# Gathered keys transposed by pairs of groups, queries held on both partition halves, eight buffers for rectified index scores

**Profile.** How to read it: one execution, slowest core, us unless ns; L and a number is a source line. 1 busy time by engine, 2 the same in 40 slices (tenths; PEclk the granted TensorE clock), 3 DMA queues, 4 the chain that set the end, 5 groups by cost and what they waited for, 6 DMA issues and landing times. The chain is left out here.

```text
span 1229.3 us, 26828 instructions
## 1 busy us (share of the span) xinstructions
PE 1120.5 (91%) x8622; PEld 900.4 (73%) x8622; DVE 1018.5 (83%) x2024; ACT 695.1 (57%) x1773; POOL 568.5 (46%) x953
## 2 busy tenths in 40 slices
PE   5999999999867989798998998989878999999998
PEld 4788888888544668587777776868756888888886
DVE  7799999999678686988887889884237899999998
ACT  5655555555445556656566665565756555555554
POOL 4233333332254646765567677476724233332331
PEclk9999999999766689899999999999977999999999
DMA  2577667767021111110111111011001677767764
GB/s 55 113 149 155 147 144 156 149 141 159 1 48 38 38 39 38 36 38 6 39 39 39 36 40 39 5 39 39 4 12 28 143 142 158 153 142 151 155 145 93
DMA packets 87482, 101.12 MB, mean 82 GB/s; under 512 B 57760, under 2 KB 71264, under 8 KB 79456
## 3 DMA queue, kind: packets, MB, share of 16 engines
q1 hardware_dynamic: 86336, 99.41, 37.0%
q10 hardware_dynamic: 1056, 0.52, 0.2%
HBM read 97.40 MB, written 2.51 MB: 81 GB/s over the span
## 5 line engine op out<-in xcount | busy, mean ns | idle before, releaser
L355 ACT ACTIVATE silu_f<-bank 128x512 f32<-128x512 f32 x264 | 158.1, 599 | 242.2 <-PE bank L528 240.8
L245 POOL CAST whi_f<-raw_f 128x256 fp32r<-128x256 f32 (+1 forms) x132 | 77.6, 588 | 357.9 <-issue 264.4
L526 PE MATMUL bank<-xhi_f,whi_f 128*128 128x512 f32 x528 | 210.0, 398 | 6.0 <-DVE act_f L446 4.6
L528 PE MATMUL bank<-xhi_f,wlo_f 128*128 128x512 f32 x528 | 209.5, 397 | 0.0
L527 PE MATMUL bank<-xlo_f,whi_f 128*128 128x512 f32 x528 | 208.2, 394 | 0.0
L466 DVE TENSOR_TENSOR alo_f<-act_f,ahi_f 128x512 fp32r<-128x512 f32 x264 | 197.4, 748 | 0.4
L461 DVE TENSOR_TENSOR act_f<-gated_f,mask_f 128x512 f32<-128x512 f32 x256 | 182.6, 713 | 17.6 <-DVE gated_f L449 5.9
L449 DVE TENSOR_TENSOR gated_f<-silu_f,bank 128x512 f32<-128x512 f32 x256 | 174.6, 682 | 14.6 <-PE bank L528 10.7
L364 ACT ACTIVATE ahi_f<-act_f 128x512 fp32r<-128x512 f32 x264 | 165.1, 625 | 12.9 <-DVE act_f L446 6.1
L1206 DVE TENSOR_SCALAR hot<-idxb,keyno 128x1024 f16<-128x1024 f16 x256 | 154.4, 647 | 0.0
L930 POOL TENSOR_TENSOR P<-P,small 128x416 f32<-128x416 f32 (+1 forms) x64 | 56.9, 889 | 183.8 <-DVE small L1230 181.5
(11 more groups left out here) (187 smaller groups left out, 2057.9 us busy)
## 6 DMA issues: line engine op xcount, KB each, us to landing
mask_f<-mask_dram_f SPq DMA_DIRECT2D x124, 512.0 KB, 5.7
idxb<-idx_dram SPq DMA_DIRECT2D x60, 256.0 KB, 3.7
raw_f<-n_ffn_expert_gate_k_dram SPq DMA_DIRECT2D x64, 64.0 KB, 5.8
raw_f<-in_ffn_expert_up_k_dram SPq DMA_DIRECT2D x64, 64.0 KB, 5.5
raw_f<-n_ffn_expert_down_k_dram SPq DMA_DIRECT2D x64, 64.0 KB, 5.2
cwin<-cpad SPq DMA_DIRECT2D x80, 16.0 KB, 1.8
mask_dram_f<-weightT_f SPq DMA_DIRECT2D x4, 256.0 KB, 3.1
out_dram<-xs SPq DMA_DIRECT2D x4, 256.0 KB, 2.7
```

The source lines that it names most:

```text
L355: act_e.activation(silu[m % 2][:, :], gate_ps[m % 2][:, :], ACT.Silu).then_inc(silu_done, 1)
L526: pe.matmul(out, whi[slot][:, i, :], hi, start=first, stop=False)
L528: return pe.matmul(out, wlo[slot][:, i, :], hi, start=False, stop=last)
```

**Starting point.**

| | before |
|---|---|
| median of 3 runs | 1231.36 us (1227.01 to 1232.15) |
| the profiled execution's own time | 1231.1 us |
| its span | 1229.3 us |
| mean granted TensorE clock | 0.937 |
| TensorE matmul busy | 1120.5 us, 91% |
| TensorE weight load busy | 900.4 us, 73% |
| VectorE busy | 1018.5 us, 83% |
| ScalarE busy | 695.1 us, 57% |
| GpSimd busy | 568.5 us, 46% |

**Task.**

```python
c_kv = x @ W_dkv
q_i = (x @ idx_wq).reshape(B_, L_, N_IDX_HEAD, D_HEAD)      # 4 index heads of 64
s_i = relu(einsum('bthd,bsd->bths', q_i, x @ idx_wk))
I = einsum('bths,h->bts', s_i, idx_w)                       # local 64 keys +inf, later keys -inf
_, idx = top_k(I, 96)
key_c, value = (c_kv @ W_uk)[bi, idx], (c_kv @ W_uv)[bi, idx]
kr_sel = (x @ W_kr)[bi, idx]
key_r = _pope(kr_sel, angles_k)                             # softplus and rotation
scores = (einsum(q_c, k_c) + einsum(query_r, key_r)) * scale
out = einsum(softmax(scores), value) @ W_out
```

**Modification.** A chunk of gathered keys has eight groups of 64 columns. Before, each group is transposed by itself onto 64 partitions, in two banks of four. Now two neighbouring groups are transposed as one 128 x 128 block, so that even groups lie on partitions 0 to 63 and odd ones on 64 to 127, in one bank, and GT is 128 partitions with half the columns. The score matmuls of odd groups need their queries on partitions 64 to 127 as well: ScalarE copies the first 64 rows of the transposed queries there, into QT_odd, ahead of its copy to QT. The rectified index scores get eight buffers where they had two.

```diff
@@ -715,7 +715,7 @@
             if i >= 0 and p >= 1:
                 a_tasks.append(("PT", i, p - 1))
             for tile, chunk in turned(i, p):
-                a_tasks += [("GT", tile, 2 * chunk + g) for g in range(2)]
+                a_tasks.append(("GT", tile, chunk))
     a_tasks.append(("ctx", NT - 1, PAIRS_B - 1))
     v_tasks.append(("out", NT - 1))
     return tuple({k: u for u, k in enumerate(tasks)} for tasks in (a_tasks, v_tasks, c_tasks))
@@ -786,7 +786,7 @@
         key3 = spare(5, 0, 1536).rearrange("p (n d) -> p n d", d=96)
         turn = [spare(5, 1536 + 128 * k, 1664 + 128 * k).rearrange("p (n d) -> p n d", d=Q4) for k in range(4)]
         idxb = sb("idxb", [128, 128 * FAR], FP16)
-        relu = [sb(f"relu{i}", [128, 512], F32) for i in range(2)]
+        relu = [sb(f"relu{i}", [128, 512], F32) for i in range(2 * IDX_HEADS)]
         score = [sb(f"score{i}", [128, L], F32) for i in range(2)]
         best = sb("best", [128, 4, 8], F32)
         which = sb("which", [128, 4, 8], mybir.dt.uint16)
@@ -796,10 +796,11 @@
         muq = [sb(f"muq{i}", [128, HEADS, R], F32) for i in range(2)]
         QI = sb("QI", [128, IDX_HEADS // 2, 128], F32)
         CQT = sb("CQT", [CQ, 128], F32)
-        GT = sb("GT", [64, GROUPS * 128], F32)
+        GT = sb("GT", [128, GROUPS // 2 * 128], F32)
         QN = [sb(f"QN{i}", [128, HEADS, 96], F32) for i in range(2)]
         qsoft = sb("qsoft", [128, HEADS, R], F32)
         QT = sb("QT", [96, 128, HEADS], F32)
+        QT_odd = sb("QT_odd", [128, 128, HEADS], F32)
         P = [sb(f"P{i}", [128, 2, SPAN], F32) for i in range(2)]
         small = [sb(f"small{i}", [128, 4, 2], F32) for i in range(2)]
         PT = [sb(f"PT{i}", [128, 4, 128], F32) for i in range(2)]
@@ -976,9 +977,9 @@
                 for s, (lo, hi) in enumerate(halves(i)):
                     for h in range(IDX_HEADS):
                         k = step[0]
-                        if k >= 2:
-                            act.wait_ge(added, k - 1)
-                        empty(("score", i, s, h), relu[k % 2][:, 0:hi - lo], ring(("score", i, s, h))[:, 0:hi - lo],
+                        if k >= len(relu):
+                            act.wait_ge(added, k - len(relu) + 1)
+                        empty(("score", i, s, h), relu[k % len(relu)][:, 0:hi - lo], ring(("score", i, s, h))[:, 0:hi - lo],
                               ACT.Relu)
                         step[0] += 1
 
@@ -1139,14 +1140,15 @@
                         for h in range(2):
 
                             key = ("QT", n, h)
+                            act.wait_ge(a_filled, A_AT[key] + 1)
+                            act.activation(QT_odd[64:128, :, 4 * h:4 * h + 4],
+                                           ring(key)[0:64, :].rearrange("c (h t) -> c t h", h=4), ACT.Copy)
                             empty(key, QT[:, :, 4 * h:4 * h + 4],
                                   ring(key)[0:96, :].rearrange("c (h t) -> c t h", h=4))
                     if i >= 0 and p >= 1:
                         weights_out(i, p - 1)
                     for tile, chunk in turned(i, p):
-                        for q in (2 * chunk, 2 * chunk + 1):
-
-                            empty(("GT", tile, q), GT[:, q * 512:(q + 1) * 512], ring(("GT", tile, q))[0:64, :])
+                        empty(("GT", tile, chunk), GT[:, chunk * 512:(chunk + 1) * 512], ring(("GT", tile, chunk))[:, :])
             context_out(NT - 1, PAIRS_B - 1)
 
         @blk.vector
@@ -1169,7 +1171,7 @@
                     for h in range(IDX_HEADS):
                         k = step[0]
                         dve.wait_ge(a_emptied, A_AT[("score", i, s, h)] + 1)
-                        r = relu[k % 2][:, 0:hi - lo]
+                        r = relu[k % len(relu)][:, 0:hi - lo]
                         if h == 0:
                             ins = dve.tensor_scalar(I[:, lo:hi], r, idxw[:, 0:1], None, ALU.mult)
                         else:
@@ -1333,18 +1335,20 @@
                 w = SPAN if far else HEAD_KEYS
                 b, tile = place(i)
 
-                o = ra(("S", i, p), ("GT", i, 2 * p + 1) if p >= 2 else ("QT", i, 1))
+                o = ra(("S", i, p), ("GT", i, p) if p >= 2 else ("QT", i, 1))
                 for k in range(2):
                     blk_no = 2 * p + k
-                    q = QT[:, blk_no * BLK:(blk_no + 1) * BLK, :].rearrange("c t h -> c (t h)")
+                    q, q_odd = (s[:, blk_no * BLK:(blk_no + 1) * BLK, :].rearrange("c t h -> c (t h)")
+                                for s in (QT, QT_odd))
                     if far:
                         lo = 128 * tile + BLK * blk_no
                         pe.matmul(o[:, k * w:(k + 1) * w], identb, smask[:, :], start=True, stop=False)
                         pe.matmul(o[:, k * w:k * w + WIN], q, keyT[:, b, lo:lo + WIN], start=False, stop=False)
                         for g in range(4):
-                            at = (4 * blk_no + g) * 128
+                            at = (2 * blk_no + g // 2) * 128
+                            rows = slice(64 * (g % 2), 64 * (g % 2) + 64)
                             last = pe.matmul(o[32 * g:32 * g + 32, k * w + WIN:(k + 1) * w],
-                                             q[0:64, 32 * g:32 * g + 32], GT[:, at:at + 128],
+                                             (q_odd if g % 2 else q)[rows, 32 * g:32 * g + 32], GT[rows, at:at + 128],
                                              start=False, stop=True)
                     else:
                         last = pe.matmul(o[:, k * w:(k + 1) * w], q, keyT[:, b, 64:64 + w], start=True, stop=True)
@@ -1380,11 +1384,11 @@
 
             def gathered_turned(n, p):
                 pe.wait_ge(g_rotated, C_AT[(n, p)] + 1)
-                for g in range(2):
-                    o = ra(("GT", n, 2 * p + g))
-                    for k in range(4):
-                        last = pe.transpose(o[0:64, 128 * k:128 * k + 128], G[n % 2][:, 8 * p + 4 * g + k, :], ident)
-                    last.then_inc(a_filled, 1)
+                o = ra(("GT", n, p))
+                for k in range(4):
+                    pair = G[n % 2][:, 8 * p + 2 * k:8 * p + 2 * k + 2, :].rearrange("p g d -> p (g d)")
+                    last = pe.transpose(o[:, 128 * k:128 * k + 128], pair, ident)
+                last.then_inc(a_filled, 1)
 
             def attend(i, p):
                 u = PAIRS_B * i + p
```

**Predicted.** The prediction took TensorE as the fullest engine in attention, with VectorE near its limit. 22 + 6 - 9 = 19 us on TensorE, at about 80% 15 us, gave 1231 - 15 = 1216 us, between 1202 and 1230.

**Outcome.**

| | before | after |
|---|---|---|
| median | 1231.36 us | 1225.12 us (14 runs, 1216.5 to 1228.35) |
| profiled execution's own time | 1231.1 us | 1226.71 us |
| its span | 1229.3 us | 1224.9 us |
| mean granted TensorE clock | 0.937 | 0.933 |
| TensorE matmul busy | 1120.5 us | 1097.3 us |

What follows compares the result with a forecast made beforehand.

Steps and rivals of the forecast that it cites:

- TensorE is the fullest engine, so its saved time shortens the stage at about 80%: Attention stage: TensorE busy 46.9 of 50 us, VectorE close behind; 19 us saved on TensorE counts as 15 us.
- the 22 us worked out from the weight loads: Gathered-key transposes on TensorE: four full-width loads (0.52 us) replace eight 64-wide (0.88 us), 60 chunks x 0.36 = 22 us.
- Eight buffers are worth 6 us, since part of the 17.6 us of waits returns: Index-score weight loads: most of their 17.6 us wait goes, part returns as waits for GpSimd and VectorE; 6 us counted.
- The copies cost half of 1.1 us in each tile, 9 us: Odd-query copies ahead of each tile's first score matmuls: up to 1.1 us per tile, half charged, 9 us for 16 tiles.
- strongest way to the other side: Attention tiles: copies land in full, 18 us, freed TensorE time becomes VectorE and GpSimd waits; about 1238 us; slower given 0.06.
- The sum: TensorE in attention: 22 + 6 - 9 = 19 us saved, at about 80% 15 us, so 1231 - 15 = 1216 us.

**Why the prediction had the direction right and a gain more than twice too large.**

The main cause of the measured 6 us gain is that two large effects nearly cancel. Eight buffers for the rectified index scores, put alone into the kernel before, took it from 1230.9 to 1195.9 us, 35 us. The copies of the queries onto the other partition half, placed ahead of each tile's scores, cost 28 us: without them the changed kernel took 1197.3 us instead of 1225.1, and 1196.5 us with as many copies placed behind the next evictions, where no score waits for them (both kernels multiply by the odd queries of another tile, so they measure a cost and are no kernels to use). The paired transposes, the part that the forecast rested on, gave nothing: with them alone the kernel took 1229.4 us, a ratio of 0.9993 (0.9978 to 1.0009).

VectorE shows it most plainly. Its work is the same in all of these kernels, 1018 to 1022 us, so what changes the time is what it waits. In the attention its waits for scores, gathered keys and rectified scores add up to 112 us before, 77 us with the buffers alone, 109 us with the pairs alone, and again 112 us with the whole change; in each profiled execution they account for the change of the span within 5 us.

The forecast was 1216 us, and its steps went so:

- *TensorE is the fullest engine, so its saved time shortens the stage at about 80%.* Wrong, and the step that failed first. TensorE was busy 24.5 us less with the pairs alone, very near the 22 us worked out from the weight loads, but the time stayed. TensorE was the fullest by share, yet what came next waited for others: in one tile with the pairs alone the shorter transposes of gathered keys were over at 442.72 us, ScalarE had copied the queries only at 443.51, and the first scores waited 0.84 us for them, where in the same tile before they had followed the transposes at once. The saving turned into waits for such copies, up from 1.8 to 5.9 us from 500 to 850 us, into waits for GpSimd's division, up from 10.1 to 16.6 us, and into a granted clock of 0.92 instead of 0.96.
- *Eight buffers are worth 6 us, since part of the 17.6 us of waits returns.* The direction was right, the size six times too small. The wait was counted as TensorE time, one by one. It was a link in a loop of three engines: VectorE frees a buffer only after its one-hot work, ScalarE can't rectify, TensorE can't go on to the query transposes, and the scores that VectorE needs right after its additions come late. In one tile ScalarE waited 4.92 us, TensorE 4.72 us, and VectorE, the engine at the other end, 3.23 us for the scores, with the query transposes at 1.94 instead of 1.08 us after TensorE's idle time. With the buffers VectorE's wait is gone and the tile's stretch went from 16.3 to 13.0 us.
- *The copies cost half of 1.1 us in each tile, 9 us.* The mechanism was right, the price three times too small. The whole is charged and more: two copies of 0.59 us in 16 tiles are 19 us, and 23 to 28 us were measured. The forecast's strongest way to the other side had both the copies in full, at 18 us, and TensorE's saving lost in waits, which is what happened; its 1238 us don't follow from these terms (1231 + 18 is 1249, or 1243 with the 6 us of the buffers), and it missed for want of the buffers' 35 us. The copies stand where TensorE waits for ScalarE (1.63 us in one tile) and VectorE for TensorE (2.11 us). The clock was lower as well (0.93 against 0.96 from 500 to 850 us with the copies later); how the 28 us split between the wait and the clock was not isolated. At nearly the same mean clock, 0.942 with the copies and 0.941 without, the fastest run with them took 1216.5 us and the slowest without 1200.2, so 16 us remain; the other 12 go along with a lower clock, be it their cause or their effect.
- *The sum.* -35 + 28 + 0 is -7 us, and -6 us was measured. The 28 us were themselves measured on the changed kernel; what this sum tests is that pairs and buffers without copies (1197.3 us) take what the buffers alone take (1195.9 us). The parts forecast, -6, +9 and -22, gave a sum of the right sign by luck, as the errors ran against each other.

The Trainium skill, in "Perfetto Trace Analysis", section "Identifying the Most-Contended Engine", says that the busy share of matmuls is no good measure of how close TensorE is to its limit, and to judge it by the floating-point work it does and the busy share of its weight loads, beside the occupancy of the others. This trace agrees: by weight loads TensorE stood at 73% before and VectorE at 83%, and taking 24.5 us of matmul busy time away moved nothing. Its section "Optimization Strategy" adds that a gap repeated on the engine that should be saturated can mean too few buffers for the next tile. That agrees with VectorE's repeated waits for the scores, 60.4 us before and 41.0 us with six more buffers.

**What to carry to other kernels.**

Where engines work down fixed lists and hold each other by buffers, price a wait by the whole loop it closes: follow it until it comes back to the fullest engine, and ask what that engine waits for. A copy set between two engines' hand-overs can cost all of its length in every round, however idle its own engine is: here 19 us of copies on an engine busy 57% of the time cost 23 to 28 us. Where nothing in the round waited for them, as many copies cost nothing. This kernel needs them in the same round, though, and whether another order of the four copies would make them cheaper there was not tried. Compare kernels by the waits of an engine whose work the change leaves alone; they say more than the busy time of the fullest one. When a change bundles parts, look for the part that breaks a loop, and try each alone: here one of three gave everything.

**What the hardware showed that was not expected.**

TensorE's granted clock went along with how busy TensorE was: from 500 to 850 us it was 0.92 with 308 us busy (the pairs alone), 0.96 with 315 us (before) and 0.98 with 329 us (the buffers alone). With less TensorE work and no gain in time (the pairs alone) the granted clock fell to between 0.928 and 0.935, where the runs of before beside it had 0.935 to 0.945, and with the buffers alone it rose to 0.948 to 0.958. In one tile before, TensorE idled 4.72 us; then the granted clock was 0.50, which is 1.2 GHz, and eight query transposes took 1.94 us, against 1.08 us with the buffers alone, without that wait and at a granted clock of 1.00, 2.4 GHz. The buffers alone left TensorE the same instructions and still cut its busy time from 1120.5 to 1098.0 us. The Trainium skill, in "TensorE: Matmul & The Clock Gate", Part 1, says that the throttled state is the default and that activity releases it, which agrees with these runs.

The changed kernel also ranged over 12 us with this clock: 1216.5 us at 0.942, 1218.2 and 1219.5 at 0.940, 1221.5 at 0.938, and 1223.5 to 1228.4 at 0.932 to 0.934.
